# Audio tower: deviations taken per token before the selection, z by a second selection matmul, and the attention added to H on GpSimd

**Profiler page.** The page is one execution under the profiler, slowest core; times in us unless marked ns, Lnnn a source line. Parts: engine busy times, 40 slices in busy tenths (PEclk is TensorE's granted clock), DMA queues, the critical chain, the costliest instruction groups (busy, mean ns, idle before and its releaser), DMA issues.

```text
span 257.8 us, 5026 instructions
## 1 busy us (share of the span) xinstructions
PE 225.0 (87%) x1585; PEld 126.3 (49%) x1585; DVE 168.5 (65%) x512; ACT 139.7 (54%) x341; POOL 119.1 (46%) x112
## 2 busy tenths in 40 slices
PE   0579986979797999998989899999999999999991
PEld 0436764646465666676654254445344443443430
DVE  4996787887969787576574457284665638274353
ACT  1311384565656575747585536554566556457640
POOL 2515250434525252243123558458565636656652
PEclk9999999999999999999999999999999999999998
DMA  4156331223322320212444580672749376293911
GB/s 112 35 142 187 85 115 42 100 92 99 84 86 67 116 71 32 69 32 72 118 115 100 133 193 3 143 153 62 169 87 232 82 176 166 54 231 91 208 32 32
DMA packets 19795, 27.20 MB, mean 106 GB/s; under 512 B 5306, under 2 KB 16826, under 8 KB 19770
## 3 DMA queue, kind: packets, MB, share of 16 engines
q10 hardware_dynamic: 6256, 13.50, 22.3%
q1 hardware_dynamic: 13514, 13.38, 19.5%
HBM read 24.89 MB, written 1.98 MB: 104 GB/s over the span
## 4 chain that ended last, share of the span: by engine, by line
PE 55%; DVE 14%; issue 10%; DMA 9%; POOL 4%; SPq 3%; ACT 3%; DVEq 0%; POOLq 0%; ACTq 0%
PE PD L943 18%; PE PD L957 16%; DVE ahead L1127 4%; DMA rdbc<-rdend 3%; PE PD L869 3%; SPq L305 2%; PE PD L893 2%; DVE nmax L1171 2%; POOL rstd L447 2%; PE PD L903 2%; DMA srow<-scored 2%; PE PD L919 2%; ACT E L596 2%; PE PD L847 2%; PE PD L858 2%
## 5 line engine op out<-in xcount | busy, mean ns | idle before, releaser
L1280 DVE SCALAR_TENSOR_TENSOR ye<-PD,b_col,mb 128x408 f32<-128x408 f32 x64 | 40.8, 640 | 47.3 <-PE PD L957 46.5
L635 ACT ACTIVATE hid<-PD,b_eff 128x816 f32<-128x816 f32 x64 | 56.6, 935 | 27.3 <-PE PD L943 23.3
L471 POOL TENSOR_TENSOR acc<-acc,ye 128x408 f32<-128x408 f32 x52 | 54.7, 1052 | 32.2 <-DVE ye L1280 29.7
L943 PE MATMUL PD<-uT,w_g 64*128 64x408 f32 x256 | 53.1, 530 | 0.4 <-ACT hid L635 0.4
L957 PE MATMUL PD<-hid,w_sb 128*64 128x408 f32 x256 | 51.2, 519 | 0.2 <-DVE ye L1280 0.2
L596 ACT ACTIVATE E<-PD,nmax 102x204 f32<-102x204 f32 x64 | 26.5, 422 | 21.1 <-DVE nmax L1171 21.1
L943 PEld LDWEIGHTS PD<-uT,w_g 64*128 64x128 f32 x256 | 21.9, 186 | 19.2 <-ACT hid L635 6.1
L957 PEld LDWEIGHTS PD<-hid,w_sb 128*64 128x64 f32 x256 | 15.5, 136 | 32.0 <-issue 26.9
L447 POOL TENSOR_TENSOR rstd<-veps,neg_half 102x8 f32<-102x8 f32 x8 | 13.1, 1638 | 35.3 <-DVE veps L1144 35.3
L453 POOL TENSOR_TENSOR rstd<-veps,neg_half 102x8 f32<-102x8 f32 x8 | 13.1, 1639 | 29.8 <-DVE veps L1198 29.8
L1127 DVE SCALAR_TENSOR_TENSOR ahead<-srow,score,PD 128x256 bf16<-128x256 f32 x56 | 23.4, 474 | 1.8 <-DMA srow<-scored 1.8
(11 more groups left out here) (153 smaller groups left out, 332.4 us busy)
## 6 DMA issues: line engine op xcount, KB each, us to landing
mb<-mixd ACTq DMA_DIRECT2D x28, 408.0 KB, 5.7
srow<-scored SPq DMA_DIRECT2D x7, 512.0 KB, 3.9
rdbc<-rdend SPq DMA_DIRECT2D x16, 102.0 KB, 2.9
rbc<-rstd2d SPq DMA_DIRECT2D x16, 102.0 KB, 2.8
mb<-mixd SPq DMA_DIRECT2D x4, 408.0 KB, 5.2
X<-in_x ACTq DMA_DIRECT2D x6, 256.0 KB, 3.0
rbc<-rstdd SPq DMA_DIRECT2D x14, 102.0 KB, 2.8
out<-y SPq DMA_DIRECT2D x7, 204.0 KB
```

Source lines behind the costliest of these rows:

```text
L471: pool.tensor_tensor(acc[n % 4][:, :], H[:, n, :] if e == 0 else acc[n % 4][:, :], ye[k % 4][:, :], ALU.add)\
L635: act.activation(hid[k % 4][:, :, :], hid_ps[k % 2][:, :, 0:C], ACT.Gelu, bias=b1_eff[:, e:e + 1]).then_inc(hid_ok, 1)
L943: last = pe.matmul(hid_ps[k % 2][:, p, 0:C], w1_g[halves[p], e, :], uT[halves[p], n, :], start=True, stop=True)
L1280: dve.scalar_tensor_tensor(out=ye[k % 4][:, :], in0=y_ps[k % 2], scalar=b2_col[:, e:e + 1], in1=mb[n % MB][:, e, :], op0=ALU.add, op1=ALU. ...
```

**Old kernel.**

| what | us |
|---|---|
| median of 3 runs | 266.22 |
| the three runs | 266.22, 268.1, 259.78 |
| the profiled execution, whole | 259.98 |
| its span, first to last instruction | 257.8 |
| busy PE / DVE / ACT / POOL | 225.0 / 168.5 / 139.7 / 119.1 |

**Task.**

```python
scores = einsum('bnd,d->bn', x, w) + b[0]
top_scores, top_indices = top_k(scores, 204)          # in falling order
h = take_along_axis(x, top_indices) * sigmoid(top_scores)
z = (h - mean(h)) / sqrt(var(h) + 1e-5)               # over 64 features
q, k, v = z @ Wq.T + bq, z @ Wk.T + bk, z @ Wv.T + bv
h = h + softmax(q @ k.T / 8) @ v @ Wo.T + bo          # rows with q[0]==0 or k[0]==0 masked
xn = layernorm(h) * gamma + beta
logits = xn @ Wr + br                                 # top 2 of 8 experts, softmax weights
out = h + sum_e w_e * (gelu(xn @ W1[e] + b1[e]) @ W2[e] + b2[e])
```

**Change tried.** The first deviation is no longer taken from the selected rows H. VectorE runs eight bn_stats per unit over the raw tokens X (`statistics`). GpSimd combines their halves in eight small instructions on 128x8 and a power (`inverse_std`), then multiplies X by it into XZ (`normalise`). The gate is folded into the epsilon: eps times (1 + exp(-score)) squared. TensorE selects twice per unit: `select_z` on XZ gives z, which ScalarE copies to zT (`copy_z`), and `select` on the gated X gives H. The mean is taken out of Wq, Wk and Wv once, at the start (`centre_weights`, six ScalarE instructions ahead of the weight transposes). `centre`, `squares`, `variance`, `var_eps`, `turn_std`, `copy_stdT`, the write and two reads of `rstdd`, VectorE's `normalise` and `spread_std0` go.

`residual` moves from VectorE to GpSimd as a plain add. bo is added in `copy_hT`, as its bias.

The stages are written anew. At stage s TensorE now selects and projects unit s, attends unit s-1 and centres unit s-2, and there is no ninth stage. `centre2` alternates between two PSUM banks. z, H and OT share one.

The core of the diff:

```diff
@@ gpsimd @@
             def apply_gate(u):
                 pool.wait_ge(gate_ok, 2 * (u + 1))
+                pool.wait_ge(xz_ok, u + 1)
...
             def inverse_std(u):
-                pool.wait_ge(veps_ok, u + 1)
...
-                pool.tensor_tensor(rstd[:, :], veps[:, :], neg_half[:, :], ALU.pow).then_inc(rstd_ok, 1)
+                st, done = stat[u % 2], SPREAD * u
+                pool.wait_ge(stat_ok, u + 1)
+                pool.tensor_tensor(apart[:, :], st[:, :, 1], st[:, :, 4], ALU.subtract).then_inc(spread_ok, 1)
+                pool.tensor_tensor(inner[:, :], st[:, :, 2], st[:, :, 5], ALU.add).then_inc(spread_ok, 1)
...
+                pool.tensor_scalar(eps_g[:, :], plus2[:, :], 4.0 * EPS, 1e30, ALU.mult, ALU.min).then_inc(spread_ok, 1)
...
+                pool.tensor_tensor(inv[:, :], spread64[:, :], neg_half[:, :], ALU.pow).then_inc(inv_ok, 1)
+
+            def normalise(u):
+                pool.wait_ge(inv_ok, u + 1)
+                if u >= 2:
+                    pool.wait_ge(zp_ok, u - 1)
+                x_u = X[:, tile(u), :].rearrange("p b (t d) -> p (b t) d", d=D)
+                pool.tensor_tensor(XZ[u % 2][:, :, :], x_u, inv[:, :, None].to_broadcast([P, TU, D]), ALU.mult).then_inc(xz_ok, 1)
...
+            def residual(u):
+                pool.wait_ge(attn_ok, u + 1)
+                pool.wait_ge(hT_ok, u + 1)
+                pool.tensor_tensor(H[:, u, :], H[:, u, :], attn[:, :], ALU.add).then_inc(h1_ok, 1)
...
             for s in range(UNITS):
                 if (u := unit(s, -1)) is not None:
+                    inverse_std(u)
+                    normalise(u)
                     apply_gate(u)
-                if (u := unit(s, 3)) is not None:
-                    scale_out(u)
-                inverse_std(s)
...
                 if (u := unit(s, -4)) is not None:
                     weigh(u)
-                if (u := unit(s, 3)) is not None:
+                if (u := unit(s, 2)) is not None:
                     inverse_std2(u)
...
+                if (u := unit(s, 1)) is not None:
+                    scale_out(u)
+                    residual(u)
...
@@ scalar @@
-                act.activation(H[:, u, :], hT_ps, ACT.Copy).then_inc(hT_ok, 1)
...
+                act.activation(H[:, u, :], hT_ps, ACT.Identity, bias=bo_col[:, 0:1]).then_inc(hT_ok, 1)
+
+            def copy_z(u):
+                act.wait_ge(zp_ok, u + 1)
...
+                act.activation(zT[u % 2][:, :], z_ps, ACT.Copy, scale=float(D) ** 0.5).then_inc(z_ok, 1)
@@ tensor @@
+            def select_z(u, pr):
+                pe.wait_ge(pick_ok, 2 * u + pr + 1)
+                pe.wait_ge(xz_ok, u + 1)
+                if u == 1:
+                    pe.wait_ge(hT_ok, u)
+                if u >= 2:
+                    pe.wait_ge(OT_ok, u - 1)
...
             for s in range(UNITS):
-                select(s, 0)
-                select(s, 1)
...
+                select_z(s, 0)
+                select_z(s, 1)
...
@@ vector @@
+            def statistics(u):
+                dve.wait_ge(x_in[u], 32 if u == 0 else 16)
                 if u >= 2:
...
+                for g in range(TU):
+                    b, t = divmod(g, T)
+                    last = dve.bn_stats(stat[u % 2][:, g, :], X[:, u * UB + b, t * D:(t + 1) * D])
+                last.then_inc(stat_ok, 1)
...
-            def residual(u):
-                dve.wait_ge(attn_ok, u + 1)
-                dve.scalar_tensor_tensor(out=H[:, u, :], in0=H[:, u, :], scalar=bo_col[:, 0:1], in1=attn[:, :],
-                                         op0=ALU.add, op1=ALU.add).then_inc(h1_ok, 1)
```

More of the change, by code:

```diff
@@ L91, in audio_tower_kernel @@
         wo_nat = sb("wo_nat", [D, D])
+        flat = sb("flat", [D, D])
+        neg_mean = sb("neg_mean", [D, 3])
+        w_cen = [sb(f"w_cen{i}", [D, 2, D]) for i in range(3)]
         woT = sb("woT", [D, D])
@@ L654, in _ @@
             exp_neg(0)
+            centre_weights()
             copy_scoreT(1)
@@ L670, in _ @@
+                if s >= 1:
+                    copy_hT(s)
+                if (u := unit(s, -2)) is not None:
+                    exp_neg(u)
                 if (u := unit(s, -4)) is not None:
                     load_x(act, u)
-                if (u := unit(s, 2)) is not None:
-                    copy_ET(u, 1)
-                squares(s)
-                if s >= 1 and (u := unit(s, -2)) is not None:
-                    copy_scoreT(u)
-                if (u := unit(s, 1)) is not None:
-                    copy_q(u)
-                    copy_k(u)
-                    softmax(u, 0, [0])
@@ L988, in _ @@
                     logits(0)
-                if s >= 1 and (u := unit(s, -2)) is not None:
+                select_z(s, 0)
+                select_z(s, 1)
+                if (u := unit(s, -2)) is not None:
                     turn_score(u)
+                if (u := unit(s, 3)) is not None:
+                    turn_std2(u)
                 if (u := unit(s, 1)) is not None:
-                    project(u)
-                    values(u)
-                variance(s)
+                    turn_exp(u, 1)
@@ L995, in _ @@
+                if s >= 1:
+                    select(s, 0)
+                    select(s, 1)
                 if (u := unit(s, 1)) is not None:
-                    scores(u, 0)
+                    turn_den(u)
+                project(s)
+                if (u := unit(s, 2)) is not None:
+                    centre2(u)
+                if s == UNITS - 1:
+                    turn_mix(0)
+                values(s)
+                scores(s, 0)
+                if s == 0:
+                    select(s, 0)
+                    select(s, 1)
@@ L997, in _ @@
+                if (u := unit(s, 1)) is not None:
+                    attend(u, 0)
+                scores(s, 1)
+                if (u := unit(s, 1)) is not None:
+                    attend(u, 1)
+                if (u := unit(s, 2)) is not None:
+                    variance2(u)
                 if s == 1:
-                    expert_bias(NE // 2, NE)
+                    pe.wait_ge(rdenT_ok, 1)
+                    expert_bias(0, NE)
                     prepare_ffn()
-                if (u := unit(s, 2)) is not None:
-                    attend(u, 0)
@@ L1002, in _ @@
-                if s >= 1:
-                    turn_std(s)
-                if (u := unit(s, 2)) is not None:
-                    attend(u, 1)
-                    turn_den(u)
-                if (u := unit(s, 3)) is not None:
-                    centre2(u)
-                if (u := unit(s, 1)) is not None:
-                    scores(u, 1)
-                if (u := unit(s, 3)) is not None:
-                    variance2(u)
-                if (u := unit(s, 1)) is not None:
-                    turn_exp(u, 0)
@@ L1016, in _ @@
-            turn_mix(0)
-            turn_exp(UNITS - 2, 1)
-            turn_std2(UNITS - 4)
-            logits(1)
-            project(UNITS - 1)
-            values(UNITS - 1)
-            scores(UNITS - 1, 0)
-            attend(UNITS - 2, 0)
-            attend(UNITS - 2, 1)
-            turn_den(UNITS - 2)
-            scores(UNITS - 1, 1)
-            turn_exp(UNITS - 1, 0)
-            centre2(UNITS - 3)
+                turn_exp(s, 0)
+            logits(1)
             turn_exp(UNITS - 1, 1)
-            variance2(UNITS - 3)
@@ L1302, in _ @@
             gate_value(1)
-            for pr in range(2):
-                compare(1, pr)
-                one_hot(1, [pr])
-            var_eps(0)
-            gate_value(2)
-            compare(2, 0)
-            score_sum(3)
-            for s in range(1, UNITS):
+            statistics(1)
+            for s in range(UNITS):
                 if s == 2:
```

371 lines of the change are left out of this document (159 added, 212 removed).

**Outcome.** Run time went down by 6.8%.

The changed kernel takes 242.51 us (median), the kernel before, timed beside it, 262.37: a ratio of 0.932, 95% interval 0.922 to 0.941. (Executions fall into a faster and a slower group, and the ratios compare the faster ones, so they are not the quotients of the medians.) Timed again, on two chips, it took 242.36 (ratio 0.928, 0.919 to 0.938) and 243.59 (0.926, 0.919 to 0.933). It is faster, by about 7%.

The account below looks back on a forecast made before the run. TensorE was taken to nearly fill stages, plus 1 to 2 us of waiting, and bound the expert part. Span 18.8 + 16.0 + 76.7 + 10.1 + 123.5 = 245.1, 247.3 with 2.2 around it; median named 250.5, range 243 to 262.

Parts of the forecast that it names:

- lead: Span start to `project(0)`: XZ of unit 0 ready at 14.9, projection at 18.8 instead of 29.34 us, gain 10.5.
- tighter stages: Six intervals between projections of units 1 and 7: 12.5 us a stage, together 76.7 against 80.06, gain 3.4.
- expert part: From `hidden(0)` to the end: TensorE's wait for `normalise2` behind `residual(7)` goes, gain 1.3, to 123.5 us.
- first interval: `project(0)` to `project(1)`: grows to 16.0 us instead of 13.70 with matmuls at the slow rate, loss 2.3.
- unit 1 to 2: Interval between projections of units 1 and 2: 13.0 us, as it carries the eight expert biases and the preparations.
- the other five and the extra 0.6: Intervals from unit 2 to 7: four at 12.5, unit 6 to 7 at 13.1, plus 0.6 from stage 2's VectorE preparation.
- drain: From the projection of unit 7 to `hidden(0)`: 10.1 us against 9.85, loss 0.2.
- The 0.3 for each of the eight: Eight small 128x8 GpSimd instructions per unit: 0.3 us each, 2.4 together, hidden below TensorE up to 0.44 each.
- early full rate: Matmuls at the front reaching full rate earlier: with bn_stats at its bound, 1.5 us off, in the range's low end 243.
- floor of 12.1: Stage length between projections with all waits hidden: 12.1 us, the low end below the 12.5 taken.
- `rden_q` near 1 us in most stages: Sign in the changed profile: VectorE's small `rden_q` held up beside GpSimd's `scale_out` and `residual`, up to 1 us more a stage.
- that rival: GpSimd becomes the bound: small instructions at 1.04 each, 17.0 us a stage, whole 285, slower; chance 0.13 including lesser slower ways.

Follow-up runs that it names:

- run with 24 more: Changed kernel with 24 more dependent small GpSimd instructions on 128x8 per unit behind the eight of `inverse_std`, results unused: 275.56 us, ratio 1.060.
- run with eight calls of fillers: Changed kernel with 16 unused identity matmuls (two per call) on TensorE ahead of the first `select_z`: median 242.35 us.
- four filler calls: Changed kernel with 8 unused identity matmuls on TensorE ahead of the first `select_z`: median 242.08 us, against 243.59 with none on the same chip.

**Why the prediction was right, and where its sizes were off.**

It said faster, by the lead, by tighter stages and by the expert part, and each came in that place. I said 250.5, and the time is 242.5, half a microsecond under the range that I gave. Its own sum for the span was 245.1 against 239.1 measured: 6.0 too much, in these terms.

| term | forecast | measured | off |
|---|---|---|---|
| lead, to `project(0)` | 18.8 | 18.26 | -0.5 |
| first interval | 16.0 | 12.57 | -3.4 |
| unit 1 to 2 | 13.0 | 14.50 | +1.5 |
| the other five and the extra 0.6 | 63.7 | 60.30 | -3.4 |
| drain | 10.1 | 10.03 | -0.1 |
| expert part | 123.5 | 123.44 | -0.1 |

**The lead was right in its steps.** XZ came 0.4 sooner than my 14.9, since the eight small instructions took 2.0 and not 2.4. The first selection ran at the slow rate, 2.99 for 16, as assumed. The 0.3 for each of the eight was lucky in part: I took a slope of 2.0 ns a column from a 128x512 product at 1.26, but the earlier trace rows also show one of the same shape at 1.04, as long as that of 128x408 at 1.05, which gives no slope at all.

**The first interval was the largest miss.** I carried the slow rate through `project`, `values`, `scores` and `select(0)`, at 1.8 + 1.9 + 1.7 + 3.0. In the trace `project` takes 0.58 for 8 at 18.26 and `select(0)` 1.60 for 16 at 21.36. I knew of the rate only from the kernel before, where 16 still took 2.99 at 22.16, and took that for a property of the time in the span. It isn't one: in the profiles above the full rate comes anywhere from 16.8 to near 34. That it came by 18.3 in this execution was not in my sum, and why it did is open. Where it came at 25.6, with eight more small instructions, the interval was 14.15, so the rate up to there is 1.6 of the 3.4; by estimate another 1.4 is `select(0)` in 1.60 instead of 3.0. An early full rate stood in the range at 1.5 and was worth some 3 in this profile. The Trainium skill, TensorE: Matmul & The Clock Gate, Part 1, says that the number of slow matmuls at a kernel's start differs between runs of one kernel; the 0.58 and the 0.96 for the same projection agree.

**The stages were right in kind and 0.5 too long.** I took 12.5 between 12.1 and 13.3; the four from unit 2 to unit 6 measured 11.87, 11.91, 11.87 and 12.18. My floor of 12.1 came from the busy time of the earlier trace rows less 1.67 plus 1.53, and TensorE now has 11.90 of it, 0.27 under the 12.17. The likely reason is that the busy time at each wait counts the tail of the group ahead of it (the row of `centre` is 0.93 long and 0.76 start to start in the earlier trace rows) and the new order has almost no waits; that is argued, not shown. That nothing but TensorE bounds the stage is shown, by the doubled `variance2`.

**VectorE.** The eight bn_stats took 1.07 together (I had 1.2), and VectorE is busy 11.10 in the stage of 11.91 (I had 11.8). Its rows beside the power that begins at 76.49, and beside one `scale_out`:

```profile
76.70 0.95 DVE L1104 TENSOR_SCALAR one_plus<-expneg 128x8 f32<-128x8 f32 x1 [0.29 <-issue]
77.81 1.07 DVE L1142 BATCH_NORM_STATS2 stat<-X 128x6 f32<-128x64 f32 x8
79.02 0.17 DVE L1170 SCALAR_TENSOR_TENSOR rden_q<-v,rden 102x8 f32<-102x8 f32 x1
...
89.92 1.05 POOL L483 TENSOR_TENSOR attn<-OT,rdbc 128x408 f32<-128x408 f32 x1
89.97 1.02 DVE L1170 SCALAR_TENSOR_TENSOR rden_q<-v,rden 102x8 f32<-102x8 f32 x1
```

I forecast `rden_q` near 1 us in most stages. It was that once, 0.38 once, and 0.17 at 54.07, 66.01 and 79.02, where it began ahead of `scale_out` or near its end. Even where it was held, TensorE waited for nothing behind it in that stage; VectorE has some 0.8 a stage to spare.

**GpSimd.** Busy 10.25 in a stage with `weigh`, where I had 11.1: the eight small ones are busy 0.19 to 0.25 each, 1.7 together instead of 2.4 (their waits for one another make that 2.0), and the rest is as priced. The edge at which GpSimd decides is borne out too. The run with 24 more carries 17.55 us, somewhat over the load of that rival (17.0), and its stages are 17.5, 17.7, 15.2 and 18.0. As a whole it took 275.6, where the rival said 285. Half of the difference is the base, 242.4 instead of 247.3; the other half is that it added 33.2 and not 37.4, since the first, second and last intervals lost 3.4, nothing and 1.7 instead of 4.5 each.

**Unit 1 to 2** is longer than I said for a reason that the sum didn't have. Three windows of two microseconds of the changed kernel, and then the first two of them in the run with eight calls of fillers:

```profile
38.00:40.00 2.00, 2.00 (x16) 1.96 (x15) 2.00 (x13) 1.63 (x5) 1.92 (x3) 0.68 0.01 4
40.00:42.00 2.00, 2.00 (x13) 1.26 (x13) 1.90 (x10) 0.85 (x1) 1.58 (x9) 0.50 0.00 0
42.00:44.00 2.00, 2.00 (x21) 1.45 (x19) 2.00 (x11) 0.93 (x3) 1.92 (x2) 0.96 0.01 4
```

```profile
38.00:40.00 2.00, 2.00 (x21) 1.96 (x21) 1.93 (x16) 2.00 (x8) 0.00 (x0) 1.00 0.02 2
40.00:42.00 2.00, 2.00 (x23) 1.39 (x22) 1.94 (x6) 1.32 (x2) 1.75 (x2) 1.00 0.02 4
```

The clock goes to 0.50 (1.2 GHz) for 3.4 us in a stretch in which TensorE is busy all the time; where it stayed at 1.00 the interval is 12.90 instead of 14.50, which is my 13.0. Of the eight profiles of this kernel and its variants, five have this interval at 14.48 to 14.53, two at 16.02 and 16.03 (a dip twice as long, clock 0.79 over the interval, with four filler calls and with the doubled `variance2`, none of whose groups falls into it), and only the one with eight filler calls at 12.90. What sets the dip off is open.

**The median.** The 6 to 8 us by which two of three executions before lay above the profiled one had no row when I forecast. They have a companion now, if not a cause: executions of the kernel before took 258.25 at a mean granted clock of 0.999, 259.26 at 0.997, 268.26 at 0.955 and 270.19 at 0.948. That is a tendency and no rule (259.71 at 0.977, 268.67 at 0.983). The profiled one had no dip while TensorE worked. I left 3.2 between the changed kernel's own sum and its median (247.3 to 250.5), and between its profiled execution and its median it was 1.4.

**Expert part.** The removed wait behind `residual` was the gain of 1.4 that I had at 1.3. With the add back on VectorE, the part is longer by 1.8.

Not tried: the new statistics without the second selection, and the new stage order without either. So how the 11.1 us of the lead split between the steps that went (centring, squares, variance, broadcast) and the stage of delay that went is not separated by a run.

**What to carry to other kernels.**

When a stage's busy time on the fullest engine is near its length, look for the loop that makes up the difference before moving work: here one line's place on VectorE was worth 1.3 of the 2.4 us in the two longest stages. Work moved to an engine with slack is free up to a number that can be measured by adding dummies, and eight more of the small instructions was where this one began to cost. A rate read early in a span is no property of that time: it came some 7 us apart in two executions that did the same up to there, so it belongs into a forecast as a range.
